# First mixture of experts: a mixed gate/up tile and a last tile split by tokens

## The edit

Gate and up weights come interleaved in one array. An expert's hidden units are cut into 128, 128, 64 and 32: the tiles of 128 stay as they are, the third product gives 64 gate and 64 up units in one tile of 128 partitions, and the last one 32 gate and 32 up units, 64 output partitions, computed twice, for the first half of the tokens into partitions 0 to 63 and for the second half into 64 to 127 of one PSUM tile. Silu and the product for these last 32 units follow in two pieces of half the tokens each. The 64 and 32 units together fill partitions 32 to 127 of the third hidden tile, partitions 0 to 31 of the down weights are zeroed, and the third down call runs over 128 rows instead of 96. The last call's wait for the hidden units moves in front of it. The shared expert's units are cut into five tiles of 128 and one mixed tile of 64 + 64; its last down call runs over partitions 64 to 127. `w_gate` and `w_up` are loaded in one transfer per expert.

```diff
+        NW = 4
+        HN, H0 = NF + 2, (1, 4, 5)
+        wgu = [ph.sb(f"wgu{p}", [P, DC, 2 * F0]) for p in range(2)]
...
-                    sp.dma_start(wg[p][:, :, :], d["w_gate"][ds(e, 1), :, :, :].rearrange("o p c f -> (o p) c f")).then_inc(weights_in[p], 16)
-                    sp.dma_start(wu[p][:, :, :], d["w_up"][ds(e, 1), :, :, :].rearrange("o p c f -> (o p) c f")).then_inc(weights_in[p], 16)
+                    sp.dma_start(wgu[p][:, :, :], d["w_gate_up"][ds(e, 1), :, :, :].rearrange("o p c f -> (o p) c f")).then_inc(weights_in[p], 16)
...
+                        act.activation(sg[q][FH:P, 0:w], pg[q][0:FH, 0:w], ACT.Silu).then_inc(silu_ready, 1)
+                        act.wait_ge(up_done, u + 1)
+                        for n in range(2):
+                            at = FH * n + FQ
+                            act.activation(narrow[p][at:at + FQ, 0:w // 2], pu[q][FH * n:FH * n + FQ, 0:w // 2], ACT.Silu).then_inc(silu_ready, 1)
...
+                        dve.tensor_tensor(h[p][FH:P, k, 0:w], sg[q][FH:P, 0:w], pg[q][FH:P, 0:w], ALU.mult).then_inc(h_ready, 1)
+                        for n in range(2):
+                            dve.wait_ge(silu_ready, HN * e + k + 2 + n)
+                            at = slice(FH * n + FQ, FH * (n + 1))
+                            dve.tensor_tensor(h[p][FQ:FH, k, w // 2 * n:w // 2 * (n + 1)], narrow[p][at, 0:w // 2], pu[q][at, 0:w // 2], ALU.mult).then_inc(h_ready, 1)
...
                         for c in range(DC):
-                            mm = pe.matmul(pg[q][0:m, 0:w], wg[p][:, c, f:f + m], xt[p][:, c, 0:w], start=(c == 0), stop=(c == DC - 1))
+                            mm = pe.matmul(pg[q][:, 0:w], wgu[p][:, c, f:f + P], xt[p][:, c, 0:w], start=(c == 0), stop=(c == DC - 1))
                         mm.then_inc(gate_done, 1)
-                        for c in range(DC):
-                            mm = pe.matmul(pu[q][0:m, 0:w], wu[p][:, c, f:f + m], xt[p][:, c, 0:w], start=(c == 0), stop=(c == DC - 1))
+                        if k < NF - 1:
+                            for c in range(DC):
+                                mm = pe.matmul(pu[q][:, 0:w], wgu[p][:, c, f + P:f + 2 * P], xt[p][:, c, 0:w], start=(c == 0), stop=(c == DC - 1))
+                        else:
+
+                            for c in range(DC):
+                                for n in range(2):
+                                    mm = pe.matmul(pu[q][FH * n:FH * (n + 1), 0:w // 2], wgu[p][:, c, f + P:f + P + FH],
+                                                   xt[p][:, c, w // 2 * n:w // 2 * (n + 1)], start=(c == 0), stop=(c == DC - 1))
                         mm.then_inc(up_done, 1)
...
-                    pe.wait_ge(h_ready, 2 + NF * (e + 1))
+                    pe.wait_ge(h_ready, H0[2] + HN * e + 1)
...
+                            if s == 0 and k == NF - 1:
+                                pe.wait_ge(h_ready, H0[1] + HN * (e + 1))
+                            mm = pe.matmul(po[(CT * p + s) % 2][:, :], h[p][:, k, s * P:(s + 1) * P], wd[p][:, k, :], start=(k == 0), stop=(k == NF - 1))
```

The shared expert:

```diff
-                for w, psum, done in ((wg, pg, gate_done), (wu, pu, up_done)):
+                for g, psum, done in ((0, pg, gate_done), (1, pu, up_done))[:2 if k < FTS else 1]:
+                    f = (2 * k + g) * P
                     for c in range(DC):
-                        mm = pe.matmul(psum[k % 2][0:m, :], w[:, c, f:f + m], t.xt[:, c, ds(n * NTOK, NTOK)], start=(c == 0), stop=(c == DC - 1))
+                        mm = pe.matmul(psum[k % 2][:, :], wgu[:, c, f:f + P], t.xt[:, c, ds(n * NTOK, NTOK)], start=(c == 0), stop=(c == DC - 1))
                     mm.then_inc(done, 1)
```

More of the change, by code:

```diff
@@ L31 @@
 ZA = 2 * B
-FT0 = [(f, min(P, F0 - f)) for f in range(0, F0, P)]
+FT0 = (F0 + P - 1) // P
+FH, FQ = 64, 32
 FS = 704
-FTS = [(0, P), (P, P), (2 * P, P), (3 * P, P), (4 * P, 96), (4 * P + 96, 96)]
+FTS = FS // P
 NTOK = 512
@@ L390, in route_and_share @@
     W = E0 + 2
-    NF = len(FTS)
+    NF = FTS + 1
     NS = NTOK // P
@@ L412, in route_and_share @@
         to = ph.sb("to", [P, TT, 8], U32)
-        wg = ph.sb("wg", [P, DC, FS])
-        wu = ph.sb("wu", [P, DC, FS])
+        wgu = ph.sb("wgu", [P, DC, 2 * FS])
         wd = ph.sb("wd", [P, NF, D])
@@ L441, in _ @@
             sp.dma_start(t.xn[:, :, IDCOL:RW], d["row_ids"]).then_inc(ids_in, 16)
[L442 to L445, removed]
+            sp.dma_start(wgu[:, :, :], d["sh_gate_up"].rearrange("(c p) f -> p c f", p=P)).then_inc(weights_in, 16)
+            sp.dma_start(wd[:, 0:FTS, :], d["sh_down"][0:FTS * P, :].rearrange("(k p) d -> p k d", p=P)).then_inc(weights_in, 16)
+            sp.dma_start(wd[FH:P, FTS, :], d["sh_down"][FTS * P:FS, :]).then_inc(weights_in, 16)
             with sp.Fori(ZA, ZN) as n:
@@ L507, in _ @@
             with act.Fori(0, T // NTOK) as n:
-                for k, (f, m) in enumerate(FTS):
+                for k in range(NF):
                     u = n * NF + k
@@ L512, in _ @@
                     act.wait_ge(h_ready, u + 1)
-                    act.activation(sg[k % 2][0:m, :], pg[k % 2][0:m, :], ACT.Silu).then_inc(silu_ready, 1)
+                    if k < FTS:
+                        act.activation(sg[k % 2][:, :], pg[k % 2][:, :], ACT.Silu).then_inc(silu_ready, 1)
+                    else:
+                        act.activation(sg[k % 2][FH:P, :], pg[k % 2][0:FH, :], ACT.Silu).then_inc(silu_ready, 1)
         @block.vector
@@ L528, in hidden @@
             def hidden(n, k):
[L529 to L533, removed]
+                if k < FTS:
+                    dve.wait_ge(up_done, n * FTS + k + 1)
+                dve.wait_ge(silu_ready, n * NF + k + 1)
+                if k < FTS:
+                    dve.tensor_tensor(h[:, k, :], sg[k % 2][:, :], pu[k % 2][:, :], ALU.mult).then_inc(h_ready, 1)
+                else:
+                    dve.tensor_tensor(h[FH:P, k, :], sg[k % 2][FH:P, :], pg[k % 2][FH:P, :], ALU.mult).then_inc(h_ready, 1)
             def add(n, s):
@@ L646, in up @@
             def up(n, k):
-                f, m = FTS[k]
                 pe.wait_ge(h_ready, n * NF + k + 1)
-                for w, psum, done in ((wg, pg, gate_done), (wu, pu, up_done)):
+                for g, psum, done in ((0, pg, gate_done), (1, pu, up_done))[:2 if k < FTS else 1]:
+                    f = (2 * k + g) * P
                     for c in range(DC):
-                        mm = pe.matmul(psum[k % 2][0:m, :], w[:, c, f:f + m], t.xt[:, c, ds(n * NTOK, NTOK)], start=(c == 0), stop=(c == DC - 1))
+                        mm = pe.matmul(psum[k % 2][:, :], wgu[:, c, f:f + P], t.xt[:, c, ds(n * NTOK, NTOK)], start=(c == 0), stop=(c == DC - 1))
                     mm.then_inc(done, 1)
@@ L659, in down @@
                     pe.wait_ge(x_added, n * NS + s + 1)
-                    for k, (f, m) in enumerate(FTS):
-                        mm = pe.matmul(po[s % 2][:, :], h[0:m, k, s * P:(s + 1) * P], wd[0:m, k, :], start=(k == 0), stop=(k == NF - 1))
+                    for k in range(NF):
+                        r = slice(0 if k < FTS else FH, P)
+                        mm = pe.matmul(po[s % 2][:, :], h[r, k, s * P:(s + 1) * P], wd[r, k, :], start=(k == 0), stop=(k == NF - 1))
                     mm.then_inc(out_done, 1)
@@ L666, in _ @@
             pe.wait_ge(logit_out, TT)
-            pe.wait_ge(weights_in, 16 * (2 + NF))
+            pe.wait_ge(weights_in, 16 * 3)
             for k in range(NF - 1):
@@ L690, in experts @@
         ph = Phase(nc, ctx, "e_")
-        NF = len(FT0)
-        wg = [ph.sb(f"wg{p}", [P, DC, F0]) for p in range(2)]
-        wu = [ph.sb(f"wu{p}", [P, DC, F0]) for p in range(2)]
+        NF = FT0
+        NW = 4
+        HN, H0 = NF + 2, (1, 4, 5)
+        wgu = [ph.sb(f"wgu{p}", [P, DC, 2 * F0]) for p in range(2)]
         wd = [ph.sb(f"wd{p}", [P, NF, D]) for p in range(2)]
@@ L705, in experts @@
         po = [ph.ps(f"po{p}", [P, D]) for p in range(2)]
+        narrow = [ph.sb(f"narrow{p}", [P, CAP // 2]) for p in range(2)]
         weights_in = [ph.sem(f"weights_in{p}") for p in range(2)]
@@ L747, in _ @@
                     sp.wait_ge(out_done, CT * (e + 1))
-                    sp.dma_start(wg[p][:, :, :], d["w_gate"][ds(e, 1), :, :, :].rearrange("o p c f -> (o p) c f")).then_inc(weights_in[p], 16)
-                    sp.dma_start(wu[p][:, :, :], d["w_up"][ds(e, 1), :, :, :].rearrange("o p c f -> (o p) c f")).then_inc(weights_in[p], 16)
-                    for k, (f, m) in enumerate(FT0):
-                        sp.dma_start(wd[p][0:m, k, :], d["w_down"][ds(e, 1), f:f + m, :].rearrange("o f d -> (o f) d")).then_inc(weights_in[p], 16)
+                    sp.dma_start(wgu[p][:, :, :], d["w_gate_up"][ds(e, 1), :, :, :].rearrange("o p c f -> (o p) c f")).then_inc(weights_in[p], 16)
+                    for k in range(NF - 1):
```

(68 more changed lines are left out.)

## What the kernel has to compute

```python
def _shared_swiglu(x, wg, wu, wd):
    return jax.nn.silu(x @ wg.T) * (x @ wu.T) @ wd.T
...
buf = jnp.zeros((E, C, D), x.dtype).at[se, pos_c].add(jnp.where(valid[:, None], x[st], jnp.zeros((), x.dtype)))
g = jnp.einsum('ecd,efd->ecf', buf, w_gate)
u = jnp.einsum('ecd,efd->ecf', buf, w_up)
eo = jnp.einsum('ecf,edf->ecd', jax.nn.silu(g) * u, w_down)
gathered = eo[se, pos_c] * (sw * valid.astype(sw.dtype))[:, None]
y = jnp.zeros_like(x).at[st].add(gathered).reshape(B, S, D)
return y + _shared_swiglu(hidden_states, sh_gate, sh_up, sh_down)
```

## Where the time went without the edit

| | |
|---|---|
| median of three runs | 2970.92 us (2970.4 to 2971.37) |
| profiled execution, its own time | 2971.41 us |
| its span | 2969.7 us |
| granted TensorE clock, mean | 0.955 |
| TensorE busy | 2705.7 us (91%) |
| VectorE, ScalarE, GpSimd busy | 1281.7, 1039.0, 1172.7 us |

### Profiler output for the unedited kernel

How to read it: one execution, slowest core, us unless ns; L and a number is a source line. 1 busy time by engine, 2 the same in 40 slices (tenths; PEclk the granted TensorE clock), 3 DMA queues, 4 the chain that set the end, 5 groups by cost and what they waited for, 6 DMA issues and landing times. The chain is left out here.

```text
span 2969.7 us, 52469 instructions
## 1 busy us (share of the span) xinstructions
PE 2705.7 (91%) x15206; PEld 1853.8 (62%) x15207; DVE 1281.7 (43%) x3890; ACT 1039.0 (35%) x3134; POOL 1172.7 (39%) x1639
## 2 busy tenths in 40 slices
PE   7899979999999999998599998999999865999997
PEld 3464437777777767776476676766766552555554
DVE  5641111121111111111377878878778743333433
ACT  1120001111111111111288877777788810112211
POOL 1125702222322323222366766757757514122222
PEclk9989999999999999999799999999999955999999
DMA  6597627777777777775815516426335008354552
GB/s 246 208 418 302 254 74 212 224 225 223 242 216 222 238 200 220 223 228 144 234 57 120 140 43 140 120 62 141 87 69 143 2 2 301 117 172 162 179 191 76
DMA packets 211789, 510.66 MB, mean 172 GB/s; under 512 B 29284, under 2 KB 72548, under 8 KB 201376
## 3 DMA queue, kind: packets, MB, share of 16 engines
q1 hardware_dynamic: 153744, 361.44, 38.1%
q0 software_dynamic: 38032, 89.79, 11.8%
q10 hardware_dynamic: 19840, 57.32, 5.6%
HBM read 330.76 MB, written 184.52 MB: 174 GB/s over the span
## 5 line engine op out<-in xcount | busy, mean ns | idle before, releaser
L1175 POOL TENSOR_SCALAR q_prob<-q_prob,q_norm 128x256 f32<-128x256 f32 x1024 | 493.5, 500 | 307.8 <-DVE q_norm L1409 307.8
L762 POOL DMA_INDIRECT rows_added<-e_eo,e_back x129 | 200.0, 1551 | 732.6 <-DVE e_eo L862 693.2
L920 PE MATMUL e_po<-e_wd,e_h 128*128 128x512 f32 (+1 forms) x774 | 343.5, 593 | 1.2 <-issue 0.7
L368 PE MATMUL q_tps<-g_ident,q_prob 128*128 128x128 f32 x2048 | 279.0, 279 | 59.3 <-POOL q_prob L1175 57.9
L905 PE MATMUL e_pg<-e_xt,e_wg 128*128 128x224 f32 (+6 forms) x1536 | 312.3, 346 | 4.8 <-DVE e_h L856 3.4
L799 ACT ACTIVATE e_sg<-e_pg 128x192 f32<-128x192 f32 (+6 forms) x192 | 66.2, 347 | 714.9 <-PE e_pg L905 526.2
L908 PE MATMUL e_pu<-e_xt,e_wu 128*128 128x224 f32 (+6 forms) x1536 | 310.3, 345 | 0.0
L368 PEld LDWEIGHTS q_tps<-g_ident,q_prob 128*128 128x128 f32 x2048 | 220.6, 141 | 125.9 <-POOL q_prob L1175 106.6
L905 PEld LDWEIGHTS e_pg<-e_xt,e_wg 128*128 128x128 f32 (+1 forms) x1536 | 268.0, 182 | 49.3 <-issue 33.7
L1300 ACT ACTIVATE q_prob<-q_masked,q_ntop 128x256 f32<-128x256 f32 x512 | 256.3, 502 | 107.1 <-DVE q_ntop L1407 106.1
L908 PEld LDWEIGHTS e_pu<-e_xt,e_wu 128*128 128x128 f32 (+1 forms) x1536 | 267.0, 182 | 14.0 <-issue 1.3
(11 more groups left out here) (250 smaller groups left out, 4053.5 us busy)
## 6 DMA issues: line engine op xcount, KB each, us to landing
e_wg<-in_w_gate SPq DMA_DIRECT2D x64, 704.0 KB, 4.3
e_wu<-in_w_up SPq DMA_DIRECT2D x64, 704.0 KB, 6.3
expert_slots<-z_zero SPq DMA_DIRECT2D x32, 1160.0 KB, 30.0
e_xs<-expert_slots ACTq DMA_DIRECT2D x63, 580.0 KB, 6.9
e_wd<-in_w_down SPq DMA_DIRECT2D x128, 256.0 KB, 8.1
q_ks<-split SPq DMA_DIRECT2D x128, 256.0 KB, 5.5
x_wgu<-in_gate_up SPq DMA_DIRECT2D x15, 2048.0 KB, 9.3
split<-q_high SPq DMA_DIRECT2D x80, 256.0 KB, 2.7
```

Of the source, the lines that this page charges most:

```text
L368: mm = pe.transpose(psum[:, c * P:(c + 1) * P], src[:, c * P:(c + 1) * P], t.ident[:, :])
L762: pool.indirect_dma_start(out=d["y"], out_offset=bass.IndirectOffsetOnAxis(ap=back[p][:, s:s + 1], axis=0), in_=eo[p][:, s, :], in_offset= ...
L920: mm = pe.matmul(po[(CT * p + s) % 2][:, :], h[p][0:m, k, s * P:(s + 1) * P], wd[p][0:m, k, :], start=(k == 0), stop=(k == NF - 1))
L1175: pool.tensor_scalar(half, half, norm[(b * NU + u) % NN][:, k:k + 1], 1.0, ALU.mult, ALU.mult).then_inc(prob_ready, 1)
```

## A guess before measuring

TensorE was taken to bound the kernel where the change acts. From 2970.9 us, 12 us for the shared expert and 35 for the experts were subtracted and 2 for waits added, giving 2926 us, range 2912 to 2946.

## Timing with the edit

Run time went up by 2.3%.

The changed kernel took 3036.54 us, the median of four runs (3027.27 to 3046.67), against 2970.66 us (2963.4 to 2971.37) before: a ratio of 1.0228, with a 95% interval of 1.0192 to 1.0265. It is slower by 66 us. The profiled execution has a span of 3044.9 us, 75.2 more than before.

| us, profiled executions | before | after | difference |
|---|---|---|---|
| start to the first gate product of the experts | 446.2 | 438.1 | -8.1 |
| first to last gate product of the experts | 946.3 | 984.7 | +38.4 |
| from there to the second mixture's first transpose (attention, routing) | 1121.6 | 1125.3 | +3.7 |
| second mixture, first transpose to last down product | 437.8 | 479.9 | +42.1 |
| rest | 17.8 | 16.9 | -0.9 |

The account below looks back on a forecast made before the run.

Parts of the forecast that it names:

- 35 us less: Experts: half-width calls save 12.7 us at 192 columns, 16.4 at 224 and 6.3 in seven wider ones, 35 us in all.
- TensorE sets the time in both stages where the change acts, so an instruction that goes is time saved: Shared expert and experts: TensorE is busy throughout at full clock; other engines matter only if they begin holding it up.
- Half-width calls side by side take 0.88 us for sixteen, since a load of 64 weight columns takes 55 ns: Experts' last tile: sixteen calls replace an up product of 1.29 us, saving 0.41 us at 192 columns, 0.63 at 224.
- The shared expert saves 12 us: Shared expert: eight instructions fewer save 3.5 us per 512-token block; the first of four, mixed with routing, may give less.
- Two more silus and products end before TensorE needs them, and the DMA engines have room: Experts: they end 1.3 us after the up product, with 2.6 us available; DMA has 23% left; 2 us allowed for waits.
- The change acts in the shared expert and the experts, and so does its price: Whole kernel: the forecast counts 12 us in the shared expert, 35 us in the experts and 2 us for waits.
- The strongest way to slower: Experts: sixteen half-width calls take 2.2 us instead of 1.3, plus 55 us overall, less 12; slower by over 0.2%: chance 0.04.

## Review

### Why the prediction was wrong

The change made the kernel 66 us slower (3036.5 against 2970.7 us), where 2926 us was forecast. There are two causes, each undone by itself on the chip. In the experts, TensorE's sequencer, which hands the instructions to the array, lost its lead before two branches of each expert, and the stage became 38 us longer where the forecast had 35 us less; with the half-width instructions moved ahead of the mixed tile, and nothing else, the kernel took 48 us less. In the second mixture, which the change does not touch, 40 additional instructions of VectorE moved its loop so that its code is fetched again in every turn, 42 us; with 87 idle instructions more, the kernel took 36 us less, and the kernel before with only 39 idle instructions took 46 us more. With both causes removed the kernel took 2951.7 us, 16 us less than before (0.9951): that is what the change is worth here, where 45 us were forecast.

- *TensorE sets the time in both stages where the change acts, so an instruction that goes is time saved.* The first half held before the change. The second did not follow: it holds for the array only as long as instructions are there to be run. That step failed. It looked for what could hold up TensorE in VectorE, ScalarE and the DMA engines, and not in its own sequencer. The last tile became shorter: sixteen instructions where eight had taken 1.30 us, and 0.81 us from its start to the next group's where nothing holds that up, with the tile moved ahead; but the sequencer, which had read the branch's count 2.8 us ahead of the transposes, now read it 1.1 us ahead, and behind the transposes it was late a second time. At the end of the products the transposes began 1.24 us after that tile's start instead of 0.81, and the down products 1.29 us after the transposes instead of 0.88. That is 0.84 us lost against 0.30 saved, and an expert of 192 columns went from 13.83 to 14.36 us (medians); the order alone brought it to 13.54.
- *Half-width calls side by side take 0.88 us for sixteen, since a load of 64 weight columns takes 55 ns.* That they run side by side was right, the price was not. The timeline shows 0.88 us too, but to the end of the last one and not to the start of the next, and that the two figures agree is chance: inside the group one starts 41 ns after the other, a quarter of the 163 ns of a full-width instruction, so the loads did not set the pace at 192 columns. The saving was sized too high because a term was missing, 0.1 us at each change between full and half width: the replaced gate and up products, 2.60 us, came to 2.30 in good order, so 0.3 us instead of 0.41, and 0.40 instead of 0.63 at 224 columns. With both causes removed the expert stage was 12 us shorter than before (934.0 against 946.3), of a forecast 35. By the medians of each width it would be 23. About half of the other 11 us goes in the first two experts: in the second one there a branch of TensorE's sequencer lasts 3.07 us instead of 0.21, while a packet of 16 KB of program code (queue 8) is fetched at 462.4 us; TensorE stands idle for 2.37 us before the down products, and behind that the granted clock is 1.2 GHz instead of 2.4 for a time, 0.76 of full speed on average from 465 to 472 us. In the kernel before such a packet, at 472.5 us, came without idle time. No run tests this.
- *The shared expert saves 12 us.* The first expert product starts 8.1 us earlier, 6.2 to 11.1 over the four profiled executions with this part of the change: the right mechanism, sized a little high.
- *Two more silus and products end before TensorE needs them, and the DMA engines have room.* Right: between 500 and 1380 us the array waits for none of the products that were added, and the DMA engines, 0.77 busy in the window from 800 to 900 us, were 0.72 busy in the slower changed kernel and 0.76 with both causes removed.
- *The change acts in the shared expert and the experts, and so does its price.* This was taken for granted and is the second failure. More than half of the loss, 42 of 75 us, lies in the last stage.
- *The strongest way to slower: half-width pairs that neither overlap nor hide their loads, 3014 us.* The side was right and the mechanism was not. They overlap and hide them.

On the lead, the page "TensorE: Matmul & The Clock Gate" of the Trainium skill (Architectural detail: the array is 16× 32×32, not 1× 128×128) gives TensorE a queue of 64. Here the count was read with 17 matmuls and their weight loads still to start, at both branches of an expert of 192 columns in the kernel before, so about 34 instructions, and with 13 matmuls at the first branch after the change; for what the sequencer's lead covers here, the measurement decides.

### What to carry to other kernels

Before making instructions ahead of a branch shorter, compare the time they last with the time that the sequencer needs for the branch (here 1.1 us from the load of the count to the next instruction of work); if they no longer cover it, put long instructions last and the short ones earlier. When a change adds instructions to an engine, look for code fetches in the later loops as well as at the stage that was changed: a loop that had its code at hand may come to fetch it in every turn, and the gain or loss of the change itself can only be read with that taken out. A kernel with the same code but a few idle instructions more or fewer on that engine is the cheapest control.

### What the runs showed of the hardware

The cost of a shift in code was not expected. A loop of 331 instructions on VectorE fetched its code once at one position, and five blocks of 8 KB a turn when it stood 40 instructions later; when it stood 128 later, it fetched its code once, as at the first. VectorE then stood still for up to 8.0 us behind the jump of a turn, where it otherwise takes 0.3 us at most, while weights, a transfer of 2 MB among them, were on their way through the same DMA engines. Which positions are good, and by what rule, the runs do not show; three were tried. The page "Runtime: NRT & Kernel Launch" of the Trainium skill (Instruction fetch mechanics) states that most engines keep 32 KiB of instructions, filled in sequence, and that a taken branch to code outside of it waits for a fetch. The trace agrees that a jump can wait for a fetch, with 41 packets in the stage instead of 6, but the packets have 8 KB on this queue where the page has blocks of 16 KiB, and the loop of 331 instructions, 21 KB by the 64 bytes of each, was fetched again although it is shorter than 32 KiB.

In the records such a fetch does not show as one: the profile put 8.52 us down to a store to DRAM and 3.74 us to "issue". The packets of the instruction queue, and gaps that recur at a loop's jump, were what told it.

Half-width float32 products in two column halves of the array ran at 41 ns each where full ones of twice the columns took 163 ns, so the loads of 64 weight columns were hidden at 96 moving columns; changing to half width and back cost 0.1 us each time.
